# A recurrent kernel with one folding product per half for bias and update share, and row inputs of 512 moving columns

### Which function is being tuned?

```python
def cell(h, x):                       # h: 8 x 512, x: 8 x 512 of one step
    gi = x @ W_ih + b_ih              # 512 x 1536, gates r, z, n
    gh = h @ W_hh + b_hh
    r = sigmoid(i_r + h_r)
    z = sigmoid(i_z + h_z)
    n = tanh(i_n + r * h_n)           # the bias of h_n lies inside the product with r
    return (1 - z) * n + z * h
```

### What was edited?

- The bank of a half is begun by one `pick` product of 128 columns per column group, whose rows hold the candidate's bias (64 columns) and the update share (64 columns) side by side in `folded_z`. Before, there were two of 64 columns. `ones_b`, `bnp` and their preparation are gone.
- A row-input product moves 512 columns at once; before, 128. Before, two pieces of four products went into each step; now one such piece goes into every second step (every step for the first eight).
- The parts of the update share are written interleaved, 64 columns of every 128; the other 64 hold zeros.
- The bias rows come from the host as three pairs, the hidden bias first; before, two pairs with the input bias first. The order within a pair is exchanged.
- The bias rows are filled by nine DMAs and a tenth that waits for six of them; before, by six.

```diff
-        NINIT = 21
+        NINIT = 14
-        row_parts = gru.enter_context(nc.sbuf_tensor("row_parts", [2, 3, D], bf16))
+        row_parts = gru.enter_context(nc.sbuf_tensor("row_parts", [3, 3, D], bf16))
...
-        parts_z = gru.enter_context(nc.sbuf_tensor("parts_z", [P, 2, 3, D], bf16))
-
-        folded = gru.enter_context(nc.sbuf_tensor("folded", [KZ, 2 * RZ, TZ // 4, D], bf16))
+        parts_z = gru.enter_context(nc.sbuf_tensor("parts_z", [P, 3, 2 * D], bf16))
+        parts_r = gru.enter_context(nc.sbuf_tensor("parts_r", [P, 3, D], bf16))
+
+        folded_z = gru.enter_context(nc.sbuf_tensor("folded_z", [KZ, RZ, TZ // 4, 2 * D], bf16))
+        folded_r = gru.enter_context(nc.sbuf_tensor("folded_r", [KZ, RZ, TZ // 4, D], bf16))
...
+        def paired(row, n):
+
+            return row.rearrange("p (g n c) -> p g n c", n=2, c=HW)[:, :, n, :]
+
+        def split(row):
+            return row.rearrange("p (g c) -> p g c", c=HW)
+
+        def part(m, k, o):
+
+            if m % 2:
+                return parts_r[:, k, o]
+            return paired(parts_z[:, k], 1)[:, o.start // HW:o.stop // HW]
+
+        def plain(m, row):
+            return row if m % 2 else split(row)
...
-        PIECES_Z = [(m, w, k) for m in range(2, NR) for w in range(C) for k in range(C)]
-        Z_AT = [min(4 * t, 2 * t + 16, len(PIECES_Z)) for t in range(T + 1)]
+        PIECES_Z = [(m, k) for m in range(2, NR) for k in range(C)]
+        Z_AT = [min(t, max(8, 8 + (t - 7) // 2), len(PIECES_Z)) for t in range(T + 1)]
...
+                NV = RZ * TZ // 4
+                for k in range(3):
+                    sp.dma_start(folded_r[K3 + k:K3 + k + 1].rearrange("p r v d -> p (r v) d"),
+                                 row_parts[1:2, k:k + 1, :].to_broadcast([1, NV, D])).then_inc(s_bzd, 16)
+                    for n, e in enumerate((2, 0)):
+                        sp.dma_start(paired(folded_z[K3 + k:K3 + k + 1, 0, 0], n), split(row_parts[e:e + 1, k])).then_inc(s_mix, 16)
+                sp.wait_ge(s_mix, 16 * 6)
+                sp.dma_start(folded_z[K3:KZ].rearrange("p r v d -> p (r v) d")[:, 1:NV, :], folded_z[K3:KZ, 0, 0:1, :].to_broadcast([3, NV - 1, 2 * D])).then_inc(s_bzd, 16)
...
-                dve.memset(bnp[:], 0.0).then_inc(s_init, 1)
-                dve.tensor_copy(bn_part[:, 0], bn[0:K3, :]).then_inc(s_init, 1)
+                dve.memset(parts_z[:], 0.0).then_inc(s_init, 1)
...
-                        a.copy(parts_z[:, m % 2, 0], zbs[m % 2][:, :]).then_inc(s_part, 1)
+                        a.copy(part(m, 0, slice(0, D)), plain(m, zbs[m % 2][:, :])).then_inc(s_part, 1)
...
-                        last = pe.matmul(zbs[e][32 * j:32 * j + 32, P * w:P * (w + 1)], xT[:, k, t0:t0 + 4, :].rearrange("p t b -> p (t b)"),
-                                         weights[:, k, P * w:P * (w + 1)], start=k == 0, stop=k == C - 1)
+                        last = pe.matmul(zbs[e][32 * j:32 * j + 32, :], xT[:, k, t0:t0 + 4, :].rearrange("p t b -> p (t b)"),
+                                         weights[:, k, 0:D], start=k == 0, stop=k == C - 1)
...
-                    for j in range(4):
-                        o = P * j + HW * a
-                        pe.matmul(bank[32 * j:32 * j + B, 0:HW], ones_b[:], bnp[:, o:o + HW], start=True, stop=False)
-                    for j in range(4):
-                        o = P * j + HW * a
-                        pe.matmul(bank[32 * j:32 * j + B, HW:P], pick[:, B * (v % 4):B * (v % 4) + B], folded[:, n % RZ, v // 4, o:o + HW], start=False, stop=False)
+                    for j in range(4):
+                        o = P * (2 * j + a)
+                        pe.matmul(bank[32 * j:32 * j + B, 0:P], pick[:, B * (v % 4):B * (v % 4) + B], folded_z[:, n % RZ, v // 4, o:o + P], start=True, stop=False)
...
-                bias_rows=np.stack([np.stack([v['L2_cond_b_ih'][o:o + 512], v['L2_cond_b_hh'][o:o + 512]]) for o in (512, 0)]),
+                bias_rows=np.stack([np.stack([v['L2_cond_b_hh'][o:o + 512], v['L2_cond_b_ih'][o:o + 512]]) for o in (512, 0, 1024)]),
```

More of the change, by code:

```diff
@@ L702, in sem @@
             return ctx.enter_context(nc.semaphore(name))
-        identz, wihZ, wih, bT, rows, h_in, bn = (kept[n] for n in ("identz", "wihZ", "wih", "bT", "rows", "h_in", "bn"))
+        identz, wihZ, wih, bT, rows, h_in = (kept[n] for n in ("identz", "wihZ", "wih", "bT", "rows", "h_in"))
         state = sb("state", [P, 2, 1 + 3 * C * B])
@@ L714, in recurrent_and_last_layer @@
         K3, KZ = 96, 99
-        ones_b = sb("ones_b", [K3, B], bf16); pick = sb("pick", [KZ, 32], bf16); pick_sum = sb("pick_sum", [K3, 32])
-        bnp = sb("bnp", [K3, D], bf16); bn_part = sb("bn_part", [K3, 2, D], bf16)
+        pick = sb("pick", [KZ, 32], bf16); pick_sum = sb("pick_sum", [K3, 32])
         br = sb("br", [P, C, NB, B])
@@ L742, in recurrent_and_last_layer @@
         s_bz, s_part, s_z_mm, s_rest = (sem(n) for n in ("rows_bias_parts", "rows_parts", "rows_products", "rows_rest"))
-        s_bzd = sem("rows_bias_in")
+        s_bzd, s_mix = sem("rows_bias_in"), sem("rows_bias_paired")
         s_zd = [sem(f"rows_in{a}") for a in range(4)]
@@ L793, in recurrent_and_last_layer @@
         NR = 2 * NZ
-        PIECES_Z = [(m, w, k) for m in range(2, NR) for w in range(C) for k in range(C)]
-        Z_AT = [min(4 * t, 2 * t + 16, len(PIECES_Z)) for t in range(T + 1)]
-        DONE_Z = {m: next(t for t in range(T) if Z_AT[t + 1] >= C * C * (m - 1)) for m in range(2, NR)}
+        PIECES_Z = [(m, k) for m in range(2, NR) for k in range(C)]
+        Z_AT = [min(t, max(8, 8 + (t - 7) // 2), len(PIECES_Z)) for t in range(T + 1)]
+        DONE_Z = {m: next(t for t in range(T) if Z_AT[t + 1] >= C * (m - 1)) for m in range(2, NR)}
         PART_Z = {DONE_Z[m] + 3 * i: (m, i) for m in range(2, NR) for i in range(2)}
@@ L837, in _ @@
                         for v in range(TZ // 4):
-                            sp.dma_start(folded[32 * k:32 * k + 32, RZ * e + n % RZ, v], parts_z[32 * v:32 * v + 32, e, k]).then_inc(s_zd[m % 4], 16)
+                            sp.dma_start((folded_z, folded_r)[e][32 * k:32 * k + 32, n % RZ, v], (parts_z, parts_r)[e][32 * v:32 * v + 32, k]).then_inc(s_zd[m % 4], 16)
             @block.gpsimd
@@ L842, in _ @@
                 pool.memset(br[:], 0.0).then_inc(f_br, 1)
-                pool.wait_ge(loaded["small"], 16 * 7)
-                pool.tensor_tensor(rows[:, 0], rows[:, 0], rows[:, 1], ALU.add).then_inc(s_bz, 1)
+                pool.wait_ge(loaded["small"], 16 * 4)
+                pool.tensor_tensor(rows[0:2, 0], rows[0:2, 0], rows[0:2, 1], ALU.add).then_inc(s_bz, 1)
                 for k in range(3):
@@ L863, in _ @@
             def _(dve):
-                dve.wait_ge(loaded["small"], 16 * 7)
+                dve.wait_ge(loaded["small"], 16 * 4)
                 dve.memset(psR[:, 0:P], 0.0).then_inc(s_init, 1)
@@ L871, in _ @@
                 dve.memset(psA[:, 0:P], 0.0).then_inc(s_init, 1)
-                dve.memset(ones_b[:], 1.0).then_inc(s_init, 1)
                 dve.memset(mean[:], -1.0 / D).then_inc(s_init, 1)
                 dve.memset(fold[:], 1.0 / 32).then_inc(s_init, 1)
-                dve.memset(bnp[:], 0.0).then_inc(s_init, 1)
-                dve.tensor_copy(bn_part[:, 0], bn[0:K3, :]).then_inc(s_init, 1)
+                dve.memset(parts_z[:], 0.0).then_inc(s_init, 1)
                 dve.tensor_tensor(pick_sum[:], identz[0:K3, 0:32], identz[0:K3, 32:64], ALU.add).then_inc(s_init, 1)
-                dve.wait_ge(s_init, 13)
+                dve.wait_ge(s_init, 11)
                 dve.tensor_tensor(pick[0:K3], pick_sum[:], identz[0:K3, 64:96], ALU.add).then_inc(s_init, 1)
[L880 to L887, removed]
                 dve.tensor_copy(held[0], h_in[:]).then_inc(s_init, 1)
@@ L895, in rest_z @@
                         dve.wait_ge(s_part, 2 * m + 1)
-                        dve.tensor_tensor(rest[:, m % 2, o], zbs[m % 2][:, o], parts_z[:, m % 2, 0, o], ALU.subtract).then_inc(s_rest, 1)
+                        dve.tensor_tensor(plain(m, rest[:, m % 2, o]), plain(m, zbs[m % 2][:, o]), part(m, 0, o), ALU.subtract).then_inc(s_rest, 1)
                     else:
                         dve.wait_ge(s_part, 2 * m + 2)
-                        dve.tensor_tensor(parts_z[:, m % 2, 2, o], rest[:, m % 2, o], parts_z[:, m % 2, 1, o], ALU.subtract).then_inc(s_rest, 1)
+                        dve.tensor_tensor(part(m, 2, o), plain(m, rest[:, m % 2, o]), part(m, 1, o), ALU.subtract).then_inc(s_rest, 1)
                 for m in range(2):
@@ L958, in part_z @@
                             a.wait_ge(s_zd[(m - 2) % 4], 192 * ((m - 2) // 4 + 1))
-                        a.copy(parts_z[:, m % 2, 0], zbs[m % 2][:, :]).then_inc(s_part, 1)
+                        a.copy(part(m, 0, slice(0, D)), plain(m, zbs[m % 2][:, :])).then_inc(s_part, 1)
                     else:
                         a.wait_ge(s_rest, 4 * m + 2)
```

(43 more changed lines are left out.)

### What does the profiler show before the change?

One profiled execution on the slowest core, in us unless ns is written; L12 is line 12 of the kernel. 1 busy time (PEld: TensorE's weight loads), 2 busy tenths in 40 slices (PEclk: granted clock), 3 DMA queues, 4 the chain that ended last, 5 costly groups with the idle time before them and its releaser, 6 DMA issues. The chain is left out here.

```text
span 2013.9 us, 90461 instructions
## 1 busy us (share of the span) xinstructions
PE 1872.5 (93%) x39794; PEld 1283.5 (64%) x39794; DVE 1173.3 (58%) x3491; ACT 866.8 (43%) x2408; POOL 321.2 (16%) x776
## 2 busy tenths in 40 slices
PE   6999999999999999996999999999999999999984
PEld 2333444444444354454888888888888888888871
DVE  5667676767676666342455555555555555555567
ACT  0554565656565556532233333333333333333334
POOL 1021212111212112101111111111111111111113
PEclk6897999999999999989999999999999999999995
DMA  6644443525262614133000000000000000000002
GB/s 156 203 134 126 126 116 103 140 75 156 67 171 56 179 43 123 45 104 124 18 18 18 18 16 17 18 18 17 19 15 18 18 18 18 18 17 19 13 4 84
DMA packets 74862, 134.17 MB, mean 67 GB/s; under 512 B 18541, under 2 KB 31773, under 8 KB 70876
## 3 DMA queue, kind: packets, MB, share of 16 engines
q1 hardware_dynamic: 70836, 126.52, 22.3%
q0 software_dynamic: 3072, 0.82, 0.2%
q10 hardware_dynamic: 560, 1.05, 0.2%
HBM read 77.03 MB, written 37.85 MB: 57 GB/s over the span
## 5 line engine op out<-in xcount | busy, mean ns | idle before, releaser
L439 DVE TENSOR_REDUCE mx<-MX 128x1 f32<-128x512 f32 x768 | 483.6, 684 | 197.8 <-PE MX L568 197.3
L1034 PE MATMUL gate<-whh,state 128*8 128x128 f32 x16384 | 536.8, 274 | 19.8 <-issue 10.1
L504 ACT ACTIVATE pr<-ST 128x512 f32<-128x512 f32 x768 | 409.6, 596 | 228.2 <-PE ST L588 227.5
L1034 PEld LDWEIGHTS gate<-whh,state 128*8 128x8 f32 x16384 | 441.3, 91 | 78.8 <-issue 32.0
L1034 PE MATMUL pg<-whh,state 128*8 128x128 f32 x8192 | 306.0, 273 | 5.5 <-issue 4.1
L568 PE MATMUL MX<-K,Q 51*128 51x512 f32 (+1 forms) x768 | 244.9, 449 | 15.5 <-DMA Q<-d_q 11.2
L588 PE MATMUL ST<-Q,K 53*128 53x512 f32 (+1 forms) x768 | 243.1, 491 | 12.4 <-ACT pr L504 8.3
L1034 PEld LDWEIGHTS pg<-whh,state 128*8 128x8 f32 x8192 | 242.8, 90 | 18.5 <-issue 15.4
L973 ACT ACTIVATE rg<-trn 128x32 f32<-128x32 f32 x256 | 59.2, 231 | 429.6 <-DVE trn L911 429.6
L588 PEld LDWEIGHTS ST<-Q,K 53*128 53x128 f32 (+1 forms) x768 | 99.9, 191 | 217.7 <-ACT pr L504 115.5
L911 DVE STREAM_TRANSPOSE trn<-gate 128x128 f32<-128x128 f32 x256 | 81.2, 317 | 248.2 <-PE gate L1034 248.2
(11 more groups left out here) (195 smaller groups left out, 2392.6 us busy)
## 6 DMA issues: line engine op xcount, KB each, us to landing
folded<-parts_z SPq DMA_DIRECT2D x384, 32.0 KB, 2.2
d_q<-hi_q SPq DMA_DIRECT2D x32, 256.0 KB, 3.5
d_q<-lo_q SPq DMA_DIRECT2D x32, 256.0 KB, 3.6
d_k<-hi_k SPq DMA_DIRECT2D x32, 256.0 KB, 2.9
d_k<-lo_k SPq DMA_DIRECT2D x32, 256.0 KB, 3.2
K<-d_k SPq DMA_DIRECT2D x64, 128.0 KB
Q<-d_q SPq DMA_DIRECT2D x64, 128.0 KB
K<-d_k SPq DMA_DIRECT2D x16, 512.0 KB
```

What stands on the lines that cost most here:

```text
L439: dve.reduce_max(mx[:, u, col:col + 1], bank[:, :], AX.X).then_inc(mx_red, 1)
L504: act.activation(pr[:, kc % 2, i], ST[n % 3][:, :], ACT.Exp, scale=SCALE[UNITS[w][0]]).then_inc(exped, 1)
L1034: last = pe.matmul(bank[32 * j:32 * j + B, 0:P], held[q][:, c, :], whh[:, c, o:o + P], start=False, stop=done and c == chunks[-1])
```

### How fast was the old version?

| | before |
|---|---|
| median of 2 runs | 2008.28 us (2006.55 to 2010.01) |
| profiled execution | 2015.71 us, its span 2013.9 us |
| TensorE (PE) busy, matmuls | 1872.5 us (93%), 39,794 |
| VectorE (DVE) busy | 1173.3 us (58%) |
| ScalarE (ACT) busy | 866.8 us (43%) |
| state products (L1034) | 24,576 matmuls of 128 columns, 273 to 274 ns each |
| folding products of the reset rows (L1048) | 1,024 matmuls of 128 columns, 221 ns each |
| queue q8, "instruction" | 312 packets, 5.11 MB |

### What was predicted before the run?

The prediction took TensorE and a dependent chain to bound each recurrence step almost equally. Its 0.06 us of work and 0.05 us from stops and hiding gave 0.11 us over some 235 steps, 26 us: 1982 us, range 1958 to 2008.

### What happened to the run time?

The kernel now needs 3.3% less time.

The changed kernel takes 1944.31 us (median of 9 runs, 1938.19 to 1949.15), the kernel before 2010.88 us (median of 8 in all): a ratio of 0.9667, 95% interval 0.9649 to 0.9686. It is 3.3% faster.

The account below looks back on a forecast made before the run.

Parts of the forecast that it names:

- the stops of 0.3 us: TensorE's "issue" stops in each recurrence step: they fall some 15% with its instructions; with more hidden by the lighter step, 0.05 us.
- stops and work together: In each recurrence step: 0.06 us of TensorE work plus 0.05 us from stops and hiding, together 0.11 us, 26 us in all.
- the 0.06 us of TensorE's work: Average gain per recurrence step, 0.12 us in every second step, the heaviest step holding about as many columns minus the folding.
- The folding's own worth: Eight of 20 folding matmuls leave each step: at most 0.23 us, taken as 0.12 us of TensorE work.
- The burst of long matmuls: Row inputs in every second step: eight matmuls of 512 columns, about 0.61 us each, about 0.9 us side by side.
- the forecast's way to a slower kernel: Burst delays state products 0.2 us every second step beyond the folding's gain: about 2031 us; chance of slower 0.04.
- The clock: Over the kernel: 1.00 before the change and should stay there.

### Why the direction was right and the size too small

**The main cause.** The kernel before was bound in its recurrence by the delivery of TensorE's instructions (matmuls and weight loads). They come in packets of 256, one about every 3.7 us, which is 70 per us. A step needed 272 and took 3.88 us. The change needs 232 a step, 65 per us at the 3.59 us that a step now takes, and so it is below the limit. In the stretch from 1100 to 1700 us the stops on "issue" went from 49.9 us (0.32 us a step) to 0.6 us. Two runs show it from both sides. With as many matmuls but a quarter of the row inputs' columns the time did not move (ratio 0.9999, 0.9977 to 1.0021), and the stops grew from 49.9 to 81.5 us. With 20 matmuls of 8 columns added to each step of the changed kernel, which brings it back to 272 instructions, the whole gain was lost (ratio to the kernel before 1.0047).

These two runs alone would fit another reading as well, that every instruction costs TensorE a fixed time. The traces speak against it. The stops are idle time, and they stand 128 weight loads apart, on whatever line that falls. And TensorE takes instructions faster than that where it has them, as in the changed kernel here:
```profile
1301.72 0.11 PEld L1057 LDWEIGHTS gate<-folded_r,pick 99*8 99x8 bf16 x4
...
1301.83 0.11 PEld L1062 LDWEIGHTS gate<-folded_z,pick 99*8 99x8 bf16 x4
...
1301.89 0.10 PEld L1062 LDWEIGHTS pg<-folded_z,pick 99*8 99x8 bf16 x4
...
1301.95 0.18 PEld L1011 LDWEIGHTS pg<-xT,wih 128*32 128x32 f32 x8
```
These are 20 weight loads in 0.41 us, 49 per us; the limit allows 35, with as many matmuls.

**The stops were priced as a share, and they are a threshold.** This is the step that failed. The prediction saw TensorE's work and the dependent chain as the bounds of a step, and the stops of 0.3 us as something beside them: it counted TensorE's instructions 15% down, let the stops fall alike and took 0.05 us a step. In fact the delivery was the bound of the whole step, and the stops are what is left over between the time that 256 instructions take to arrive and the time in which the step would use them. A quantity of that kind does not fall by 15% when the demand does; it falls to nothing once the demand is under the supply. The stops measured 0.32 us a step and vanished; over the 235 steps of the forecast that is 75 us in place of 12.

What the step gained is the distance from this bound to the next one: 3.90 less 3.55 us in the stretch from 1100 to 1700 us, 0.35 us a step where 0.11 had been forecast for stops and work together. That it is so near the 0.32 us of the stops is in part chance. Without the stops and without the wait for the half state, a step of the weight loads fell from 3.50 to 3.06 us; the wait for the half state rose by 0.41 us and took nearly all of that back. How much of the 0.35 us is owed to the 0.06 us of TensorE's work that the forecast also counted was not measured apart.

The trace before had what was needed. The stops lie 128 weight loads apart, on whatever line that falls, and end every 3.65 us. The instruction queue brings 16.4 KB a packet, 312 packets for 79,588 matmuls and loads, which is 255 a packet. The Trainium skill, "Advanced Engine Details and Errata", ISA Cache, says that a line of the instruction cache is 16 KB, 256 instructions, and that there are only two lines; the trace agrees with the size of the line. How many lines there are, no run here shows. And in the last steps of the kernel before, after the row inputs, the count is already 232 a step: a step takes 3.57 us there, and the stops are gone.

**The folding's own worth did not appear.** Eight short matmuls fewer in each step were priced as 0.12 us of TensorE's work. With the one folding product alone (row inputs of 128 columns put back) the ratio was 0.9809. With the long row inputs alone it was 0.9648, as much as both together (0.9667). So the folding adds nothing measurable once the row inputs are long: either part brings the count near or below the limit (256 and 248 a step, from 272), and behind the limit lies another bound. Terms that work on one threshold must not be added.

**The burst of long matmuls was sized nearly right.** Eight matmuls of 512 columns side by side were put at 0.9 us, and measured 1.04 us from the first start to the last end, 592 ns each where 0.61 us had been taken. That the burst would hold up the state products by 0.2 us in every second step was the forecast's way to a slower kernel. The steps with the burst take 3.65 us and those without 3.46 in the stretch, so the 0.2 us are there. But before they are paid, the limit of 3.9 us a step is gone.

**What binds now.** In the steps without the burst, the dependent chain: the state products start 0.06 us after the half state is there, and the weight loads stood 0.47 us for it. TensorE itself is hardly idle then, for its last input matmuls end only as the state products start. In the steps with the burst the first state product starts 0.30 us after the half state, behind the long matmuls. The clock was 1.00 in that stretch of both kernels, as forecast, and has no part in it.

**Open.** The trace shows the delivery as a round trip. In the kernel before it takes 1.1 us from a block's first load to the start of the next packet, 1.0 us for the packet, and 1.4 us from its end to the first load of the next block. The packet is on its way for little more than a quarter of the 3.7 us, so its transfer alone is not the limit. That a packet is asked for only when a block is begun fits these times but is an inference. What would shorten the trip was not tried, nor was whether the kernel's own DMA traffic can lengthen it (DMA share of the core 0.07 before, 0.10 after; with row inputs of 128 columns and the one folding product, at 0.10, the packets began 3.74 us apart, and before, at 0.07, 3.67).

### What carries over to other kernels?

In an unrolled program with many small matmuls, count instructions as well as columns: divide TensorE's matmuls and weight loads by the time of the stage, and if that comes near 70 per us, and idle time on "issue" appears every 128 weight loads whatever the line, the instructions are likely to be the bound. The packets of the instruction queue settle it: here one came about every 3.7 us where they were the bound, and every 3.9 us where they were not. Then fewer and larger instructions win, even with the same columns and a burst that costs something, and making the matmuls shorter wins nothing. Price such a change by the new demand against the rate, not by the share of instructions that it removes, and do not add the gains of two parts that both cross the limit.

### What did the runs show of the hardware that was not expected?

- TensorE's stops on "issue" stood 128 weight loads and as many matmuls apart in the kernel before, or a multiple of that where a block ended without one (84 and 30 of 119 distances; the other five are one load short). With 272 instructions a step they moved backwards through it; with 256 they stayed on one line.
- A block of 256 instructions took 3.67 us to arrive in the kernel before and 3.71 us in the one with narrow row inputs, whatever they were: matmuls of 32 to 256 columns, float32 or bfloat16. It is a mean: single blocks of the kernel before that ended on a stop took from 3.47 to 4.30 us.
- The packets of 16.4 KB never overlapped, and each took about 1.0 us of the 3.7.
- Between 272, 248 and 232 instructions a step the stops at the ends of blocks fall from 49.9 to 8.3 us in 600 us, and then to nothing, with hardly a difference in time between the last two (ratios 0.9648 and 0.9667).
- Weight loads can stand on "issue" without such a stop: 13.0 us in 600 us with the row inputs of 512 columns alone, while the long matmuls ran.
